# The attention's past products by bank and its sums by block, two sums per mamba tile, and another order of the later calls

## What was changed

- `sums` makes two products for a tile, not three; `decay` has two planes. `decayed` takes its factor from the last column of `L`, so it waits for `L`, and `between(g)` for `xdec` of chunk g-2.
- `past` is called for one bank at a time, copies `prev` ahead of the product, and waits for 11 halves of gathers where its bank holds channel blocks of the first half only, else for all 12. What follows it is now `past_weights`. `past_sums` is called per block.
- The calls of all four engines stand in another order. There are as many `stay_warm` calls as before, 58 lines, in part elsewhere.

```diff
-        decay = ring("decay", 2, [P, 3, NC, NH])
+        decay = ring("decay", 2, [P, 2, NC, NH])
...
-        p_dt, p_sums = turns[0][:, 0:NC * NH], turns[0][:, 0:3 * NC * NH]
+        p_dt, p_sums = turns[0][:, 0:NC * NH], turns[0][:, 0:2 * NC * NH]
...
             def decayed(g):
-                n, c = divmod(g, NC)
                 at(pool, gt_free, g + 1)
-                if c == 0:
-                    pool.wait_ge(decay_ready, n + 1)
-                v.tensor_tensor(xdec[g % 2][:, :, :], xdt[g % 2][:, :, :], heads(decay[n % 2][:, 1, c, :]), ALU.mult)\
+                at(pool, L_ready, g + 1)
+                v.tensor_tensor(xdec[g % 2][:, :, :], xdt[g % 2][:, :, :], heads(L[g % 2][:, :, Q - 1]), ALU.mult)\
                     .then_inc(xdec_ready, 1)
...
-                for k, w in enumerate((tri, low, ones)):
+                for k, w in enumerate((tri, ones)):
...
             def between(g):
                 at(act, diff_full, g + 1)
                 at(act, mt_ready, g - 1)
+                at(act, xdec_ready, g - 1)
...
-            def past_sums():
-
-                for f_ in range(NF):
+            def past_sums(f_):
+
+                if f_ % FPB == 0:
                     act.wait_ge(prod_step, f_ // FPB + 1)
...
+            def past(b_):
+
+                dve.wait_ge(gathered, 2 * NPREV - (1 if (b_ + 1) * FPB <= NF // 2 else 0))
+                k = slice(b_ * FPB, min((b_ + 1) * FPB, NF))
+                n = k.stop - k.start
+                m3 = m_banks[b_][:, 0:n * (D + 1)].rearrange("p (f c) -> p f c", c=D + 1)
+                v.tensor_copy(prev[:, k, 1], m3[:, :, D]).then_inc(prev_step, 1)
+                v.tensor_tensor(prod[:, k, :], m3[:, :, 0:D], wvn[:, k, :], ALU.mult).then_inc(prod_step, 1)
+
+            def past_weights():
+
                 dve.wait_ge(prev_step, len(m_banks))
...
```

Three stretches of the new orders, TensorE's opening, VectorE's opening and VectorE's end of the attention:

```diff
             project_x(0, 1)
             project_x(0, 0)
+            stay_warm(p_out)
             differences(0)
             stay_warm(p_out)
             sums(0)
-            differences(1)
             stay_warm(p_out)
             turn_in(1)
             stay_warm(p_out)
+            differences(1)
             differences(2)
-            stay_warm(p_out)
             project_z(0, 0)
             project_z(0, 1)
-            stay_warm(p_out)
-            stay_warm(p_out)
             chunk_front(0)
...
             convolution(0, 1, 0)
+            convolution(0, 1, 1)
+            convolution(0, 1, 2)
             convolution(0, 0, 0)
             convolution(0, 0, 1)
             convolution(0, 0, 2)
-            convolution(0, 1, 1)
-            convolution(0, 1, 2)
-            magnitudes()
             chunk_front(0)
...
             weigh_values(6)
-            scan_own(5)
-            past()
+            past(0)
             scan_own(6)
             clip_own(7)
+            past(1)
+            past(2)
             weigh_values(7)
+            past_weights()
+            scan_own(7)
+            past_values()
             gate_own(0)
-            past_values()
+            gate_own(1)
             out_own(0)
-            scan_own(7)
-            gate_own(1)
             gate_own(2)
...
```

More of the change, by code:

```diff
@@ L423, in _ @@
             steps(0)
+            gated_wout(0)
+            gated_wout(1)
             steps(1)
+            carried_taps(0)
             steps(2)
             steps(3)
-            gated_wout(0)
-            gated_wout(1)
             masked(0)
             decayed(0)
+            fade(1)
             decayed(1)
-            carried_taps(0)
             masked(1)
+            decayed(2)
+            fade(2)
             masked(2)
-            fade(1)
-            fade(2)
             steps(4)
-            decayed(2)
@@ L439, in _ @@
-            decayed(3)
+            steps(5)
             masked(3)
             fade(3)
-            fade(4)
-            steps(5)
             steps(6)
+            decayed(3)
             masked(4)
             decayed(4)
+            fade(4)
+            masked(5)
             decayed(5)
+            fade(5)
+            steps(7)
+            add_input(0)
             decayed(6)
-            steps(7)
-            fade(5)
-            masked(5)
             masked(6)
-            steps(8)
             fade(6)
@@ L455, in _ @@
             masked(7)
+            decayed(7)
+            steps(8)
+            steps(9)
             carried_taps(1)
-            decayed(7)
-            add_input(0)
             fade(7)
-            steps(9)
             steps(10)
+            steps(11)
             masked(8)
             decayed(8)
-            decayed(9)
-            steps(11)
             fade(9)
             masked(9)
+            decayed(9)
+            fade(10)
+            add_input(1)
             decayed(10)
-            add_input(1)
@@ L470, in _ @@
             masked(10)
-            fade(10)
             masked(11)
-            fade(11)
-            decayed(11)
             steps(12)
             steps(13)
+            decayed(11)
+            fade(11)
+            fade(12)
             steps(14)
+            decayed(12)
             masked(12)
-            fade(12)
-            decayed(12)
+            masked(13)
             steps(15)
-            masked(13)
             masked(14)
             decayed(13)
+            decayed(14)
             fade(13)
@@ L850, in _ @@
             chunk_back(1)
+            chunk_front(3)
+            project_out(0)
+            sums(1)
             differences(3)
-            sums(1)
-            project_out(0)
-            chunk_front(3)
+            turn_y(1)
             chunk_back(2)
-            turn_y(1)
+            differences(4)
             project_z(1, 0)
+            project_z(1, 1)
             project_out(1)
-            project_z(1, 1)
+            chunk_front(4)
             chunk_back(3)
             turn_y(2)
-            chunk_front(4)
+            differences(5)
@@ L863, in _ @@
+            chunk_front(5)
             project_out(2)
-            differences(4)
+            chunk_back(4)
             turn_y(3)
-            chunk_front(5)
+            differences(6)
             project_out(3)
-            differences(5)
+            chunk_back(5)
+            differences(7)
+            turn_y(4)
+            turn_in(2)
             chunk_front(6)
-            chunk_back(4)
-            turn_in(2)
-            differences(6)
+            project_out(4)
             project_dt(2)
-            project_x(2, 1)
@@ L875, in _ @@
[L875 to L881, removed]
+            chunk_front(7)
+            project_x(2, 2)
+            chunk_back(6)
+            turn_y(5)
+            project_x(2, 0)
+            project_x(2, 1)
+            project_out(5)
             differences(8)
-            project_out(4)
             sums(2)
+            turn_y(6)
             chunk_back(7)
-            turn_y(5)
+            differences(9)
@@ L887, in _ @@
             project_z(2, 0)
-            project_out(5)
             mean_weight(1)
+            project_out(6)
+            chunk_front(8)
+            turn_y(7)
             project_z(2, 1)
[L891 to L894, removed]
             chunk_front(9)
-            turn_y(7)
             chunk_back(8)
+            project_out(7)
             chunk_front(10)
-            project_out(7)
             differences(10)
-            turn_y(8)
@@ L902, in _ @@
             chunk_back(9)
             turn_in(3)
+            turn_y(8)
+            chunk_front(11)
+            project_x(3, 0)
             project_out(8)
-            chunk_front(11)
+            project_dt(3)
             project_x(3, 1)
-            project_dt(3)
-            project_x(3, 0)
             differences(11)
+            project_x(3, 2)
+            turn_y(9)
             chunk_back(10)
-            turn_y(9)
-            project_x(3, 2)
+            project_z(3, 0)
+            project_z(3, 1)
@@ L913, in _ @@
             project_out(9)
+            differences(12)
             chunk_back(11)
-            project_z(3, 0)
+            sums(3)
             turn_y(10)
-            project_z(3, 1)
+            chunk_front(12)
             project_out(10)
-            differences(12)
-            sums(3)
-            chunk_front(12)
             differences(13)
@@ L925, in _ @@
             project_out(11)
+            differences(14)
             chunk_front(14)
-            differences(14)
             chunk_back(12)
+            differences(15)
             ffn_turn(0)
-            differences(15)
+            chunk_front(15)
+            turn_y(12)
             ffn_up(0, 0)
-            chunk_front(15)
             ffn_up(0, 1)
             chunk_back(13)
-            turn_y(12)
             ffn_up(0, 2)
@@ L973, in _ @@
             ffn_down(1, 2)
-            ffn_down(1, 3)
             keys(1, 1)
+            stay_warm(flat4(p_diff), G)
             ffn_sums(1, 0)
             ffn_sums(1, 1)
+            ffn_down(1, 3)
+            gather(0, 0)
             keys(2, 0)
```

(208 more changed lines are left out.)

120 lines of the change are left out of this document (41 added, 79 removed).

## The computation

```python
# 1  two mamba2 layers; per token t and head h (4 heads of 64, state 64)
dt = softplus(dt + dt_bias);  dA = exp(dt * -exp(A_log))
state = dA * state + (dt * x)[..., None] * B          # over 1024 tokens
y = state @ C + D * x;  y = rms(y * silu(z)) * rms_w;  h = y @ out_w.T + res
x = layernorm(x + h)
# 2  ternary feed-forward, x = layernorm(x + ffn(x))
# 3  attention over all earlier tokens of the sequence, 1024 channels
e  = exp(clip(W + K, -20, 10));  eu = exp(clip(U + K, -20, 10))
A  = shift(cumsum(e * V)) + eu * V;  B = shift(cumsum(e)) + eu
x  = layernorm(x + (sigmoid(R) * A / B) @ Wo.T + bo)
# 4  16 routed experts, x = layernorm(x + moe(x))
```

## The kernel as it stood

| | us |
|---|---|
| median of 3 runs | 201.68 (200.56 to 202.12) |
| the profiled execution's own time | 202.43 |
| its span, core 6, the slowest | 200.6 |
| spans of the other cores | 198.0 to 199.5 |
| busy PE, PEld, DVE, ACT, POOL | 186.5, 146.9, 155.6, 128.7, 90.4 |
| granted clock of TensorE, mean by core | 0.988 to 1.000 |

### Its profile

The page is one execution under the profiler, slowest core; times in us unless marked ns, Lnnn a source line. Parts: engine busy times, 40 slices in busy tenths (PEclk is TensorE's granted clock), DMA queues, the critical chain, the costliest instruction groups (busy, mean ns, idle before and its releaser), DMA issues.

```text
span 200.6 us, 3525 instructions; the slowest of 8 cores (198.0 to 200.6 us)
## 1 busy us (share of the span) xinstructions
PE 186.5 (93%) x1116; PEld 146.9 (73%) x1116; DVE 155.6 (78%) x445; ACT 128.7 (64%) x308; POOL 90.4 (45%) x124
## 2 busy tenths in 40 slices
PE   7799999999999999999899999999999899678990
PEld 3556868867678886776699765878777699577880
DVE  3478589868799679985888986537769989985983
ACT  2257987986659948888663556925468359924440
POOL 4045577465679647739489400870015323400000
PEclk9969999999999999999999999999999999999998
DMA  5799990000000000000000000000000000000000
GB/s 85 188 261 292 233 340 29 0 3 2 0 0 3 2 0 3 2 0 0 0 5 0 0 0 3 0 0 0 5 2 0 0 3 0 0 0 3 0 0 26
DMA packets 3704, 7.47 MB, mean 37 GB/s; under 512 B 1507, under 2 KB 1763, under 8 KB 3559
## 3 DMA queue, kind: packets, MB, share of 16 engines
q1 hardware_dynamic: 3687, 7.26, 13.4%
HBM read 7.12 MB, written 0.13 MB: 36 GB/s over the span
## 4 chain that ended last, share of the span: by engine, by line
PE 68%; DVE 15%; ACT 9%; DMA 3%; issue 3%; SPq 1%; DVEq 0%; ACTq 0%
PE p_y L608 5%; PE p_diff L576 5%; PE turn L553 5%; PE turn L731 4%; PE p_ds L613 3%; PE p_out L632 3%; DMA x<-in_x 3%; PE p_y L601 2%; ACT L1172 2%; PE turn L569 2%; PE turn L718 2%; PE p_gt L586 2%; PE p_ds L809 2%; DVE w L1802 2%; PE p_gt L676 2%
## 5 line engine op out<-in xcount | busy, mean ns | idle before, releaser
L1567 DVE SCALAR_TENSOR_TENSOR acc<-turn,par,acc 128x511 f32<-128x511 f32 (+2 forms) x36 | 26.2, 744 | 3.7 <-ACT acc L1125 3.3
L311 POOL TENSOR_TENSOR st<-a,cst 128x512 f32<-128x512 f32 x16 | 17.5, 1102 | 17.2 <-DVE a L1552 11.0
L336 POOL TENSOR_TENSOR mt<-gm,L 128x512 f32<-128x512 f32 x16 | 20.4, 1273 | 10.0 <-DVE gm L1575 6.0
L397 POOL TENSOR_TENSOR w<-run,w 128x512 f32<-128x512 f32 x8 | 10.6, 1327 | 30.0 <-DVE run L1796 30.0
L1172 ACT ACT_TABLE_LOAD x16 | 20.5, 1283 | 0.3
L576 PE MATMUL p_diff<-st,cst 128*128 128x512 f32 x32 | 16.6, 602 | 0.1
L608 PE MATMUL p_y<-xdt,mt 128*128 128x64 f32 x128 | 16.1, 268 | 0.0
L608 PEld LDWEIGHTS p_y<-xdt,mt 128*128 128x128 f32 x128 | 15.6, 192 | 0.0
L553 PE MATMUL turn<-u,win 128*128 128x512 f32 x24 | 13.7, 665 | 0.4 <-DVE raw L1540 0.4
L345 POOL TENSOR_TENSOR xdec<-xdt,decay 128x256 f32<-128x256 f32 x16 | 10.2, 642 | 6.8 <-DVE btok L1577 6.8
L1138 ACT ACTIVATE L<-p_diff 128x512 f32<-128x512 f32 x16 | 9.5, 591 | 4.1 <-PE p_diff L576 3.9
(11 more groups left out here) (291 smaller groups left out, 535.5 us busy)
## 6 DMA issues: line engine op xcount, KB each, us to landing
watt<-in_watt SPq DMA_DIRECT2D x1, 1536.0 KB
win<-in_win SPq DMA_DIRECT2D x2, 322.0 KB, 4.9
x<-in_x SPq DMA_DIRECT2D x2, 256.0 KB, 4.4
wvn<-in_wvn SPq DMA_DIRECT2D x1, 512.0 KB
wo<-in_wo SPq DMA_DIRECT2D x1, 512.0 KB
gproj<-in_gproj SPq DMA_DIRECT2D x1, 512.0 KB
uproj<-in_uproj SPq DMA_DIRECT2D x1, 512.0 KB
dproj<-in_dproj SPq DMA_DIRECT2D x1, 512.0 KB
```

What stands on the lines that cost most here:

```text
L311: v.tensor_tensor(st[g % 2][:, :, :], a[n % 2][:, c, :].unsqueeze(2).broadcast_to([P, NH, Q]), tri.unsqueeze(1).broadcast_to([P, NH, Q]), ...
L336: v.tensor_tensor(mt[g % 2][:, :, :], gm[g % 2][:, :].unsqueeze(1).broadcast_to([P, NH, Q]), L[g % 2][:, :, :], ALU.mult).then_inc(mt_read ...
L397: v.tensor_tensor(w4[f_][:, 2:, 1:], run[f_][:, :, 0:OWN], w4[f_][:, 2:, 1:], ALU.add).then_inc(ab_ready, 1)
L1567: v.scalar_tensor_tensor(acc[:, j, late:], turns[XBANK[i]][:, 0:TT - late], par[:, l, w:w + 1], acc[:, j, late:], ALU.mult, ALU.add).then_ ...
```

## Expected

TensorE was taken to bound the mamba tiles and VectorE the stretch from 153.8 to 178.2 us. The sum was 201.7 - 0.8 (shorter sums) - 0.7 (VectorE's waits) = 200.2 us, opening zero; range 197.2 to 203.0.

## On the chip

The edit cost 2.8% of the run time.

The kernel became slower: 207.09 us (205.96 to 207.91) against 201.18 us, ratio 1.0283 with a 95% interval of 1.0236 to 1.033. The forecast was 200.2 us, 197.2 to 203.0: the time went the other way and left the range. The ratio leaves out one slow execution of the four, 207.53 us, which the median of 207.09 us includes.

A forecast was written before the change was run, and what follows sets the result against it.

The forecast's parts named there:

- The opening costs zero: Before the first chunk: `differences(1)` comes 0.6 us later, but fillers of about that length are gone, so zero was counted.
- What leaves TensorE's stream comes off the end nearly whole: Mamba tiles, where TensorE sets the pace: two of six `sums` instructions go, saving 0.19 us a tile, 0.8 us for four.
- The exchange of factors costs no time by itself: Mamba tiles: `xdec` takes the same product from another tile and waits for `L`, on which `mt` waits anyway; no time.
- The attention, 0.7 us to gain: 153.8 to 178.2 us, VectorE's pace: waits of 0.17 us (last gather) and 0.55 us (weight tile) can go; 0.7 us counted.
- The way to a slower kernel that it named: `between(g)` waits for `xdec` of chunk g-2, 0.2 us in 16 chunks, plus opening's 0.6 us: 204.7 us; over 1% slower 0.17.

## Afterwards

### Why the prediction was wrong

It forecast 200.2 us: 0.8 us gained as two of the six instructions of the sums leave TensorE, zero in the opening, 0.7 us gained in VectorE's waits at the attention's end. Measured were 207.09 us against 201.18 us.

**The main cause, left out of the sum: the fillers and TensorE's clock, about 3.2 us.** The prediction took `stay_warm`, the products that nobody reads, as time on the path, to be netted against other delays. It put TensorE's clock at nothing. The change moved these fillers away from the gaps at the end of the mamba layers and behind the attention's last product. There TensorE was granted 1.2 instead of 2.4 GHz for 3.4 us at a time, five times on four of the eight cores in the profiled execution. Counted from the first exponential, one fall made a core 1.3 to 1.8 us later in the traces taken. With the fillers alone put back at both places the kernel took 203.89 us instead of 207.09. With those of the first place alone it took 206.71 us, since other cores then fell at the second. The cores that kept their clock took 200.6 to 201.7 us with the fillers and without them, so nothing but the clock changed. There is a third place that no filler here covers: right behind sixteen products of one column, where one core of the changed kernel fell at 109.4 us, and where cores also fell with the old fillers and the old order.

**"The opening costs zero": wrong, it costs 1.2 us.** It rightly foresaw the product `differences(1)` coming later, 0.6 us; measured from the first exponential to the second it was 0.82 us. But it looked at TensorE's calls alone. GpSimd's calls had moved as well: it finished the input of that product at 15.81 instead of 13.2 us, just ahead of its start at 16.06 us. And the prediction set against the delay fillers that stand in TensorE's waiting time, where taking them out gives nothing: TensorE waited 1.03 us for GpSimd's `st` and 0.58 us for ScalarE's silu instead. The first gated output was 0.92 us later from the first exponential, and that one 0.3 us later, in a kernel with more fillers ahead of it; no run separates those.

**"What leaves TensorE's stream comes off the end nearly whole", 0.8 us: not seen.** The instructions did go (0.58 us became 0.35). In the kernel with the new structure, the old order and two GpSimd calls moved, the stretch from the first exponential to the fourth gated output went from 25.14 to 25.09 us on core 4, 0.05 us; over all mamba tiles it grew by 1.05 us. A busy share of 39.8 of 40 us did not say that a shorter product ends the tile sooner. Of the growth 0.73 us are one VectorE operation that GpSimd held up; the rest is open, and so is where exactly the 0.2 us of each tile went.

**"The exchange of factors costs no time by itself": right only with an order that fits.** `xdec` now waits for `L` in an engine that works in order. With the old order the kernel took 210.99 us, as GpSimd stood 7.0 us in that wait with ready work behind it. With two calls moved it took 203.07 us, and 201.65 and 201.98 us in the two of its eight executions that kept the clock. The new order avoids the hole: GpSimd's only long wait for `xdec` in it is 3.5 us for VectorE's `btok`, not for `L`.

**The attention, 0.7 us to gain: the wait went, and other work took its place.** The 0.55 us of wait for a weight tile did go; the 0.17 us for the last gather stayed (0.19 us). Splitting `past` did help, by 0.4 us (in the old order, from the last mamba sum to the last scan, 54.30 us became 53.90). But in the new order VectorE's row ahead of the gather took 20.41 instead of 19.83 us: a clip of 0.34 us had moved into it from a place where VectorE has nothing to do, and a second clip of 0.40 us took 1.45 us beside GpSimd. The prediction was right that VectorE set the pace and that ScalarE did not: the end of the row, from the last weighted values to the last output, took 8.53 us against 8.61. With the attention alone in the old order, its fillers too, the kernel took 205.19 us; 0.65 us of the gain are this order, and the rest is put down to the clock behind it.

**The way to a slower kernel that it named, 204.7 us through waits of the exponential for `xdec`, was not the one.** TensorE's idle time did grow, from 2.1 to 5.5 us between 13 and 120 us, but in few large gaps, the largest in the opening, not in each chunk.

What is open: with the clock kept, 2.8 us of loss remain (203.89 against 201.06 us), of which 0.3, 0.9, 0.5 and 0.3 us are placed (ahead of the first exponential, opening, mamba tiles, from there to the attention's layer norm) and 0.8 us are not. Which of the moved calls cost the 0.5 us in the mamba tiles was not tried, nor was the new order with the old structure. Nor was a filler tried behind the products of one column.

### What to carry to other kernels

A filler on TensorE can be worth more than its length costs: before an order is changed, list the gaps that fillers bridge (here 0.5 to 1.6 us), see that each stays bridged, and read the granted clock of every core in several executions, because on many cores one fall is enough to set the time. When an operation gets a new input, look in its in-order engine for ready work behind it. Before work is moved to fill one engine's wait, ask whether it leaves a place where that engine waited anyway, and compare two orders only after the same set of calls.

### What the hardware showed that was not expected

TensorE's clock fell though no single idle gap just ahead of it was over 1.6 us (0.47 and 0.59 us at the mamba's end), and only on some cores of the same program. It also fell at 109.4 us behind 7.4 us in which TensorE counts as busy throughout, 1.84 us of it sixteen products with a single column. Fourteen falls in the profiled executions of six of the seven kernels with the new structure came within 0.5 us of the start of the last of such sixteen products, in the old order and the new, with all the old fillers and without. The one profiled execution of the kernel before has none there. A VectorE operation on 128x128 took 1.075 instead of 0.341 us beside a GpSimd operation of 1.04 us.
